# ViT tower on one core: gated product kept in the up projection's PSUM bank, and another order of steps

## Chip, core, metric

The program runs on one core of a Trainium2 chip. The metric is the device time of one execution in microseconds. The engines are TensorE (PE in rows; PEld are its weight loads), VectorE (DVE), ScalarE (ACT), GpSimd (POOL) and SyncE (SP), which only issues DMAs here.

## What is computed

128 images pass through one tower block: patch embedding and softmax attention, then linear attention, then a feed-forward part with 16 routed experts (4 chosen per token) and two shared ones.

```python
tokens = concat(cls, patches @ W_map.T + b_map) + pos
x = layernorm_over_image(tokens) * ln_w + ln_b            # q, k, v of each of 12 heads from x
h = tokens + softmax(q @ k.T / 4) @ v
h = h + (gelu(q2) @ gelu(k2.T @ v2 / 4)) @ w_proj + b_proj      # from layernorm(h)
x = layernorm(h)
c = routing weights of the 16 experts (4 of them not zero)
hid = silu(x @ Wg + bg) * (x @ Wu + bu)                   # every expert, and the shared ones
out = h + sum over experts of c * (hid @ Wd + bd) + shared
```

## The kernel before

Images go in 64 pairs, image `a` and image `b` of a pair; a token block is 100 partitions, two blocks per image. The program is one fixed list of steps per turn, `ORDER_OF_STEPS` (line 98), and `walk` on every engine goes through the same list, 68 turns long, and issues that engine's part of each step. `a.S1/0` is step S1 of image a, part 0. Each step has a number of turns by which it lags (`pairs_back`), so that one turn works on several pairs at once. Each engine is in order; semaphores tie them together.

Steps that the text names: EM and EM_END (patch embedding, 18 matmuls each), Q, K, V (projections; V is line 1247), S1 (scores for the row maximum, line 1263, read by VectorE's `row_max`, line 974), MT (turns the maxima, which a DMA then spreads), S2 (scores again, less the maximum, line 1289, read by ScalarE's exponent, line 719), PV, OT (attention output), KV, LQ, KVT, GW, Y (linear attention), XT2, XT3 (transposes), LN2S, LN3S (VectorE's statistics, lines 996 and 999), RT, ROUTE, CT (router), DT (last transposes). S1 and S2 take two PSUM banks of a ring of four, every other attention step takes one; a step waits until the reader of the bank's last tenant is done. S1 and S2 use a part of the 128 rows of the array at a time (`tile_position=(lo, 0)`, 48 or 64 rows).

The feed-forward hidden dimension is cut into 14 units `u` of up to 128 rows, 394 tokens wide. On TensorE, G/u writes the gate projection into `bank_g`, U/u the up projection into `bank_u` (both line 1179, five matmuls), DN/u multiplies a finished unit into `bank_d` (lines 1453 to 1457). There is one `bank_g` and one `bank_u`. Around them, for unit u:

- ScalarE: `th = tanh(bank_g / 2 + bias / 2)` (line 830).
- VectorE at list place U/u: `ga = (bank_g + bias) * cs` (`gated`, lines 1128 and 1132; `cs` holds routing weights).
- VectorE at list place G/(u+1): `hidden`: the product `(bank_u + bias) * ga` (line 1147, semaphore `upped`), then the last step `(th + 1) * product` (line 1151, semaphore `hidden`).
- ScalarE rounds the result to f16 (line 846) and GpSimd subtracts to get the rest (line 639), at place SPLIT/u.

`ga` is two tiles of SBUF, and `ub` is another name for them, so line 1147 writes over its own input and line 1151 does so again:

```python
ub = ga
...
nc.vector.scalar_tensor_tensor(out=ub[u % 2][0:n, 0:FT], in0=bank_u[0:n, 0:FT], ...
nc.vector.scalar_tensor_tensor(out=ub[u % 2][0:n, 0:FT], in0=th[u % 2][0:n, 0:FT], ...
```

G/(u+1) waits for `gated` of unit u, U/(u+1) for `upped` of unit u (`ffn_value`, line 1435).

GpSimd also makes the f16 rests of the patches (line 606), and of other tensors, reading SBUF each time.

Of the kernel before, what the change touches and what calls it, by code (L numbers as in the profile page):

```python
# [97 lines left out]
ORDER_OF_STEPS = """
    b.OT/1 CB/0 a.Q/0 a.Q/1 a.Q/2 SPLIT/0 CB/1 b.LN2S CB/2 DN/13 SPLIT/1 U/2 CB/3 b.EM b.EM_END a.XS
    a.DT a.K/0 CB/4 a.K/1 G/3 CB/5 a.K/2 CB/6 b.MEAN b.LN2A DN/0 a.KV/1 SPLIT/2 U/3 b.VAR a.V G/4 CB/7  # L100
    a.LQ a.S1/0 b.DT SPLIT/3 U/4 a.S1/1 a.KVT b.XT2 G/5 SPLIT/4 CB/8 a.S1/2 U/5 b.KV/0 a.KVM b.KV/1 b.N1
    a.S1/3 G/6 b.LQ a.S1/4 U/6 b.XT SPLIT/5 b.XT/1 DN/1 G/7 a.S1/5 a.GW b.Q/0 U/7 SPLIT/6 b.Q/1 b.Q/2
    DN/2 DN/3 b.K/0 b.K/1 b.KVT G/8 a.MT b.K/2 b.KVM b.V U/8 b.S1/0 DN/4 b.XS SPLIT/7 b.S1/1 CB/9 G/9
    b.GW a.Y a.S2/0 U/9 DN/5 DN/6 SPLIT/8 a.LN3S CB/10 a.S2/1 a.S2/2 G/10 b.S1/2 DN/7 a.S2/3 U/10 CB/11
    a.S2/4 SPLIT/9 b.S1/3 G/11 a.S2/5 b.Y U/11 SPLIT/10 a.LN3A b.S1/4 b.LN3S a.PV/0 a.PV/1 a.PV/2 G/12
    b.S1/5 U/12 SPLIT/11 a.OT/0 a.OT/1 b.MT b.LN3A a.EM G/13 a.XT3 a.LN2S U/13 a.EM_END b.XT3 HL DN/8
    SPLIT/12 b.S2/0 a.MEAN RT DN/9 ROUTE/0 b.S2/1 ROUTE/1 b.S2/2 G/0 DN/10 b.S2/3 a.VAR a.LN2A DN/11
    SPLIT/13 U/0 b.S2/4 b.S2/5 DN/12 G/1 a.N1 ROUTE/2 ROUTE/3 U/1 a.XT2 b.PV/0 b.PV/1 b.PV/2 a.KV/0 a.XT
    b.OT/0 a.XT/1 CT G/2
"""  # L110


# [63 lines left out]


def vit_tower(nc, x, w_patch, pos, tok_add, ln_w, ln_b, w_split, bq, bk, bv, w_proj, b_proj,
# [19 lines left out]
    with ctx:  # L198
# [664 lines left out]
        def _(dve):  # L863
# [38 lines left out]
            for rows, m, j0 in bias_rows:  # L902
                copies = rows[96:128, :].rearrange("p (x e) -> p x e", x=6)
                for copy in (1, 2):
# [234 lines left out]
            def hidden_last(j, a, k):
                hidden(j, UNITS - 1)  # L1140

            def hidden(j, u):
# [12 lines left out]
            def result(j, a, k):
                dve.wait_ge(sem["DT"][a], nth("DT", j))
                if later(j):
# [8 lines left out]
                          ROUTE=route, CT=gates_out, G=hidden_before, U=gated, HL=hidden_last, DT=result))  # L1166

        @block.tensor
        def _(pe):
# [436 lines left out]
```

## Time and profile before

| | us |
|---|---|
| median of 3 runs (4991.75 to 4995.75) | 4995.67 |
| the profiled execution's own time | 4991.83 |
| its span | 4990.0 |
| TensorE busy | 4810.1 (96%) |
| VectorE busy | 4333.3 (87%) |
| ScalarE busy | 3681.1 (74%) |
| GpSimd busy | 2795.9 (56%) |

The span is the time from the first to the last instruction of the program. A matmul's row gives its start and a modelled end; matmuls overlap in the pipeline, so the distance from one start to the next is what a matmul costs TensorE. For VectorE too, the next instruction may start shortly before the row of the one before it ends. Idle time of an engine is put down to the instruction whose semaphore ended it.

### The profile page before, as it was taken

The numbers are of one execution on the slowest core, as the hardware profiler recorded it, in microseconds if no ns is written. First come the engines' busy times: TensorE is split into PE (matmuls) and PEld (weight loads), VectorE is DVE, ScalarE is ACT, GpSimd is POOL, SyncE is SP. The second block draws the span as 40 slices with busy tenths as digits, with TensorE's granted clock in tenths as the row PEclk, the third lists the DMA queues.
The fourth block names the chain that finished last, engine by engine and source line by source line (L and its number), as shares of the span: only waits on it lengthen the run. The fifth ranks groups of instructions, "written<-read, shape, count | busy, mean of one in ns | idle before, by whom it ended". The sixth has DMA issues, their size and how long they took to land.

```text
span 4990.0 us, 133115 instructions
## 1 busy us (share of the span) xinstructions
PE 4810.1 (96%) x46464; PEld 3290.4 (66%) x46464; DVE 4333.3 (87%) x9213; ACT 3681.1 (74%) x7425; POOL 2795.9 (56%) x4068
## 2 busy tenths in 40 slices
PE   1899999999999999999999999999999999999998
PEld 1566666666666666666666666666666666666665
DVE  5689889888888889889889889889888898888886
ACT  1677777777777777777777777777777777777774
POOL 1455555655655555555555555555555555555554
PEclk8899999999999999999999999999999999999999
DMA  2112112112112112111111111121121121121111
GB/s 89 36 44 65 54 45 66 52 47 66 50 49 66 50 50 63 51 51 57 54 53 56 51 59 56 50 59 56 50 59 56 48 61 56 46 64 55 44 46 48
DMA packets 240408, 272.07 MB, mean 55 GB/s; under 512 B 33153, under 2 KB 232584, under 8 KB 239496
## 3 DMA queue, kind: packets, MB, share of 16 engines
q1 hardware_dynamic: 239752, 263.57, 18.0%
q8 instruction: 382, 6.26, 0.5%
q14 instruction: 274, 2.24, 0.1%
HBM read 241.56 MB, written 21.27 MB: 53 GB/s over the span
## 4 chain that ended last, share of the span: by engine, by line
PE 89%; DVE 6%; issue 4%; DMA 1%; ACT 0%; SPq 0%; POOLq 0%; POOL 0%; DVEq 0%; ACTq 0%
PE bank_g L1179 15%; PE bank_u L1179 14%; PE ring L1179 7%; PE ring L1305 6%; PE ring L1263 5%; PE ring L1289 4%; PE bank_d L1453 3%; PE bank_d L1457 3%; PE bank_d L1456 3%; PE bank_d L1455 3%; PE bank_d L1454 3%; PE ring L1214 3%; PE ring L1192 2%; PE ring L1194 2%; PE ring L1193 2%
## 5 line engine op out<-in xcount | busy, mean ns | idle before, releaser
L639 POOL TENSOR_TENSOR hid<-ga,hid 128x394 f16<-128x394 f32 (+1 forms) x896 | 849.5, 948 | 667.0 <-ACT hid L846 553.2
L974 DVE TENSOR_REDUCE mx<-ring 100x4 f16<-100x788 f32 x768 | 751.1, 978 | 217.7 <-PE ring L1263 206.9
L1151 DVE SCALAR_TENSOR_TENSOR ga<-th,ga 128x394 f32<-128x394 f32 (+1 forms) x896 | 842.7, 940 | 30.7
L719 ACT ACTIVATE probs<-ring 100x800 f32<-100x800 f32 x768 | 620.6, 834 | 182.3 <-PE ring L1289 177.8
L1179 PE MATMUL bank_g<-xp,w_high 128*128 128x394 f16 x2688 | 745.1, 331 | 9.6 <-DVE ga L1128 8.6
L1179 PE MATMUL bank_u<-xp,w_high 128*128 128x394 f16 x2688 | 744.1, 331 | 0.8 <-DVE ga L1147 0.8
L830 ACT ACTIVATE th<-bank_g,half_gbias 128x394 f32<-128x394 f32 (+1 forms) x896 | 527.7, 589 | 237.8 <-PE bank_g L1179 228.4
L1179 PE MATMUL bank_g<-xp,w_low 128*128 128x394 f16 x1792 | 591.4, 330 | 0.0
L1179 PE MATMUL bank_u<-xp,w_low 128*128 128x394 f16 x1792 | 591.2, 330 | 0.0
L1147 DVE SCALAR_TENSOR_TENSOR ga<-bank_u,ubias,ga 128x394 f32<-128x394 f32 (+1 forms) x896 | 552.9, 617 | 39.7 <-PE bank_u L1179 28.6
L1128 DVE SCALAR_TENSOR_TENSOR ga<-bank_g,gbias,cs 128x394 f32<-128x394 f32 x768 | 474.0, 617 | 39.6 <-ACT th L830 26.1
L846 ACT ACTIVATE hid<-ga 128x394 f16<-128x394 f32 (+1 forms) x896 | 473.1, 528 | 28.8 <-DVE ga L1151 28.8
L1192 PE MATMUL ring<-wp_high,x 128*100 128x192 f16 x1536 | 380.1, 247 | 84.9 <-POOL x L606 84.2
L606 POOL TENSOR_TENSOR x<-xin,x 128x1200 f16<-128x1200 f32 x128 | 315.8, 2467 | 146.1 <-ACT x L798 136.1
L1194 PE MATMUL ring<-wp_high,x 128*100 128x192 f16 x1536 | 379.2, 247 | 0.0
L1193 PE MATMUL ring<-wp_low,x 128*100 128x192 f16 x1536 | 379.2, 247 | 0.0
L1179 PEld LDWEIGHTS bank_g<-xp,w_high 128*128 128x128 f16 x2688 | 222.9, 99 | 157.0 <-issue 19.7
L1179 PEld LDWEIGHTS bank_u<-xp,w_high 128*128 128x128 f16 x2688 | 228.0, 99 | 140.1 <-DVE ga L1147 1.6
L572 POOL TENSOR_TENSOR h<-tok,ms 100x192 f32<-100x192 f32 x256 | 152.2, 594 | 282.6 <-DVE ms L990 252.0
L701 ACT ACTIVATE ks<-ring 128x400 f16<-128x400 f32 x384 | 178.7, 500 | 168.4 <-PE ring L1235 168.3
L1453 PE MATMUL bank_d<-hid,wd 128*128 128x394 f16 (+1 forms) x896 | 297.6, 332 | 0.0
L1457 PE MATMUL bank_d<-hid,wd 128*128 128x394 f16 (+1 forms) x896 | 295.9, 330 | 0.0
(225 smaller groups left out, 13156.1 us busy)
## 6 DMA issues: line engine op xcount, KB each, us to landing
xin<-in_x SPq DMA_DIRECT2D x128, 600.0 KB, 4.6
cs<-gates_turned SPq DMA_DIRECT2D x512, 147.8 KB, 3.0
cs<-gates_turned SPq DMA_DIRECT2D x512, 98.5 KB, 3.1
cs<-gates_turned SPq DMA_DIRECT2D x512, 49.2 KB, 2.7
out<-res SPq DMA_DIRECT2D x64, 300.0 KB
qs<-mxt SPq DMA_DIRECT2D x256, 2.3 KB
probs<-in_w_split SPq DMA_DIRECT2D x1, 1728.0 KB, 8.8
gates_turned<-ct SPq DMA_DIRECT2D x64, 24.6 KB, 1.5
```

The source lines that it names most:

```text
L639: nc.gpsimd.tensor_tensor(hid[0:n, u % HID_SLOTS, 1, 0:FT], ub[u % 2][0:n, 0:FT], hid[0:n, u % HID_SLOTS, 0, 0:FT], ALU.subtract).then_inc ...
L719: nc.scalar.activation(probs[0:TR, 2 * j:2 * j + 2, :, :].rearrange("p h t n -> p h (t n)"), ring_both(("S2", a, j))[0:TR, :, 0:2 * TC], A ...
L830: nc.scalar.activation(th[u % 2][0:n, 0:FT], bank_g[0:n, 0:FT], ACT.Tanh, scale=0.5, bias=half_gbias[0:n, m:m + 1]).then_inc(pair_sem["tan ...
L846: nc.scalar.activation(hid[0:n, u % HID_SLOTS, 0, 0:FT], ub[u % 2][0:n, 0:FT], ACT.Copy).then_inc(pair_sem["hidden_high"], 1)
L974: nc.vector.tensor_reduce(mx[a][:, :, 2 * j:2 * j + 2].rearrange("p t y -> p y t"), ring_both(("S1", a, j))[0:TR, :, 0:2 * TC].rearrange(" ...
L1128: nc.vector.scalar_tensor_tensor(out=ga[u % 2][0:n, 0:FT], in0=bank_g[0:n, 0:FT], scalar=gbias[0:n, m:m + 1], in1=cs[(u - SHARED_UNITS) % ...
L1147: nc.vector.scalar_tensor_tensor(out=ub[u % 2][0:n, 0:FT], in0=bank_u[0:n, 0:FT], scalar=ubias[0:n, m:m + 1], in1=ga[u % 2][0:n, 0:FT], op ...
L1151: nc.vector.scalar_tensor_tensor(out=ub[u % 2][0:n, 0:FT], in0=th[u % 2][0:n, 0:FT], scalar=1.0, in1=ub[u % 2][0:n, 0:FT], op0=ALU.add, op ...
L1179: last = mm(dst, stationary(blk, w, row), moving(blk, w, row), start=n == 0, stop=n == 4)
L1192: mm(dst, high, wp_high[:, c, :], start=c == 0, stop=False)
L1193: mm(dst, high, wp_low[:, c, :], start=False, stop=False)
L1194: last = mm(dst, low, wp_high[:, c, :], start=False, stop=c == CIN - 1)
```

## The change

The product of line 1147 is written back into `bank_u` in place of `ga`, and line 1151 reads it from there, so its two inputs are `th` in SBUF and `bank_u` in PSUM; its output is the `ga` tile as before. `bank_u` is now in use until line 1151 is done, so U/(u+1) waits for `hidden` of unit u in place of `upped`. The list of steps is another one (the same steps, also GpSimd's and the DMAs' places), and a rule is added that SPLIT/u comes behind SPLIT/(u-1). No instruction is added or removed in a turn. The largest lag of a step goes from 4 turns to 3.

```diff
-    b.OT/1 CB/0 a.Q/0 a.Q/1 a.Q/2 SPLIT/0 CB/1 b.LN2S CB/2 DN/13 SPLIT/1 U/2 CB/3 b.EM b.EM_END a.XS
-    a.DT a.K/0 CB/4 a.K/1 G/3 CB/5 a.K/2 CB/6 b.MEAN b.LN2A DN/0 a.KV/1 SPLIT/2 U/3 b.VAR a.V G/4 CB/7
...
-    b.GW a.Y a.S2/0 U/9 DN/5 DN/6 SPLIT/8 a.LN3S CB/10 a.S2/1 a.S2/2 G/10 b.S1/2 DN/7 a.S2/3 U/10 CB/11
-    a.S2/4 SPLIT/9 b.S1/3 G/11 a.S2/5 b.Y U/11 SPLIT/10 a.LN3A b.S1/4 b.LN3S a.PV/0 a.PV/1 a.PV/2 G/12
...
+    CB/8 b.K/2 DN/3 b.GW b.V G/9 b.S1/0 a.S2/0 DN/4 SPLIT/8 U/9 b.XS a.Y b.Y G/10 a.S2/1 CB/9 b.S1/1
+    a.XS DN/5 U/10 b.S1/2 SPLIT/9 a.S2/2 a.LN3S DN/6 a.S2/3 G/11 b.S1/3 SPLIT/10 a.S2/4 DN/7 U/11 a.S2/5
+    CB/10 b.S1/4 a.LN3A G/12 b.LN3S a.PV/0 a.PV/1 a.PV/2 SPLIT/11 b.LN3A U/12 CB/11 b.S1/5 a.OT/0 G/13
...
+    SPLIT/0 b.EM a.K/0 SPLIT/1 DN/13 b.EM_END a.K/1 a.K/2 CB/1 U/2 a.KV/0 CB/2 a.KV/1 b.LN2S a.V b.MEAN
+    G/3 SPLIT/2 a.S1/0 CB/3 a.S1/1 DN/0 U/3 CB/4 b.LN2A b.VAR a.LQ CB/5 b.DT G/4 a.DT SPLIT/3 a.KVT CB/6
...
-        return [("G", a + 1, 0) if a < UNITS - 1 else ("HL", 0, 0)]
+        return [("G", a + 1, 0) if a < UNITS - 1 else ("HL", 0, 0)] + ([("SPLIT", a - 1, 0)] if a else [])
...
-                nc.vector.scalar_tensor_tensor(out=ub[u % 2][0:n, 0:FT], in0=bank_u[0:n, 0:FT],
+                nc.vector.scalar_tensor_tensor(out=bank_u[0:n, 0:FT], in0=bank_u[0:n, 0:FT],
                                                scalar=ubias[0:n, m:m + 1], in1=ga[u % 2][0:n, 0:FT],
...
                 nc.vector.scalar_tensor_tensor(out=ub[u % 2][0:n, 0:FT], in0=th[u % 2][0:n, 0:FT], scalar=1.0,
-                                               in1=ub[u % 2][0:n, 0:FT], op0=ALU.add, op1=ALU.mult
+                                               in1=bank_u[0:n, 0:FT], op0=ALU.add, op1=ALU.mult
...
                 if u >= 1:
-                    pe.wait_ge(pair_sem["upped"], nth("upped", j, u - 1))
+                    pe.wait_ge(pair_sem["hidden"], nth("hidden", j, u - 1))
                 elif later(j):
-                    pe.wait_ge(pair_sem["upped"], nth("upped", j - 1, UNITS - 1))
+                    pe.wait_ge(pair_sem["hidden"], nth("hidden", j - 1, UNITS - 1))
```

TensorE between G/10 and G/11, before (line 1263 is an S1 step of four matmuls, line 1289 an S2 step; `x3` is three more of the same):

```order
L1263 MATMUL ring<-ks,qs 100x197 [waits probs_0,k_made_1,q_made_1]
L1263 MATMUL ring<-ks,qs 100x197 x3
L1453 MATMUL bank_d<-hid,wd 128x394 [waits hidden_low]
L1454 MATMUL bank_d<-hid,wd 128x394
L1455 MATMUL bank_d<-hid,wd 128x394
L1456 MATMUL bank_d<-hid,wd 128x394
L1457 MATMUL bank_d<-hid,wd 128x394
L1289 MATMUL ring<-qs,ks 100x200 [waits probs_0,max_spread_0]
L1289 MATMUL ring<-qs,ks 100x200 x3
L1179 MATMUL bank_u<-xp,w_high 128x394 [waits upped]
L1179 MATMUL bank_u<-xp,w_high 128x394
L1179 MATMUL bank_u<-xp,w_low 128x394
```

TensorE between U/10 and G/11, with the change:

```order
L1263 MATMUL ring<-ks,qs 100x197 [waits probs_0,k_made_1,q_made_1]
L1263 MATMUL ring<-ks,qs 100x197 x3
L1289 MATMUL ring<-qs,ks 100x200 [waits row_max_1,max_spread_0]
L1289 MATMUL ring<-qs,ks 100x200 x3
L1453 MATMUL bank_d<-hid,wd 128x394 [waits hidden_low]
L1454 MATMUL bank_d<-hid,wd 128x394
L1455 MATMUL bank_d<-hid,wd 128x394
L1456 MATMUL bank_d<-hid,wd 128x394
L1457 MATMUL bank_d<-hid,wd 128x394
L1289 MATMUL ring<-qs,ks 100x200 [waits row_max_1,max_spread_0]
L1289 MATMUL ring<-qs,ks 100x200 x3
L1179 MATMUL bank_g<-xp,w_high 128x394 [waits gated]
```

The scores steps stood one by one between units, and now S1 and S2 stand next to each other; U/10 itself, just ahead of the second piece, waits for `hidden`.

VectorE ahead of the value projection a.V, before (lines 934 and 937 are EM_END's token sums, line 969 the K steps, 1147 and 1151 `hidden` of unit 2):

```order
L937 TENSOR_REDUCE rsum<-tok 100x2 [waits tokens_1]
L1160 TENSOR_TENSOR res<-ring,h_0_0 100x384 [waits stored,DT_0]
L969 SCALAR_TENSOR_TENSOR ks<-ks,low_rows,ring 128x400 [waits k_high_0] x2
L1147 SCALAR_TENSOR_TENSOR ga<-bank_u,ubias,ga 128x394 [waits gated,U]
L1151 SCALAR_TENSOR_TENSOR ga<-th,ga 128x394 [waits upped]
L969 SCALAR_TENSOR_TENSOR ks<-ks,low_rows,ring 128x400 [waits k_high_0]
L1128 SCALAR_TENSOR_TENSOR ga<-bank_g,gbias,cs 128x394 [waits gates_spread1,hidden_low,tanh]
```

VectorE in the same place, with the change:

```order
L962 SCALAR_TENSOR_TENSOR qs<-qs,low_rows,ring 128x400 [waits q_high_0]
L1147 SCALAR_TENSOR_TENSOR bank_u<-bank_u,ubias,ga 64x394 [waits gated,U]
L1151 SCALAR_TENSOR_TENSOR ga<-th,bank_u 64x394 [waits upped]
L962 SCALAR_TENSOR_TENSOR qs<-qs,low_rows,ring 128x400 [waits q_high_0] x2
L969 SCALAR_TENSOR_TENSOR ks<-ks,low_rows,ring 128x400 [waits k_high_0]
L934 TENSOR_TENSOR tok<-ring,table 100x384 [waits h1_1,EM_1]
L937 TENSOR_REDUCE rsum<-tok 100x2 [waits tokens_1]
L969 SCALAR_TENSOR_TENSOR ks<-ks,low_rows,ring 128x400 [waits k_high_0] x2
L1128 SCALAR_TENSOR_TENSOR ga<-bank_g,gbias,cs 128x394 [waits gates_spread0,hidden_low,tanh]
```

`hidden` of unit 2 stood between the second and third K step; now no `hidden` stands there, the nearest ahead (of unit 1) comes before the second Q step.

## Rows read from the trace of the kernel before

**Rows 1.** The page: span and busy time of each engine

```profile
span 4990.0 us, 133115 instructions
PE 4810.1 (96%) x46464; PEld 3290.4 (66%) x46464; DVE 4333.3 (87%) x9213; ACT 3681.1 (74%) x7425; POOL 2795.9 (56%) x4068
```

**Rows 2.** Windows, 500 to 4500 us: length, then busy us (instructions) by engine

```profile
500.00:4500.00 4000.00, 3964.97 (x38584) 2719.03 (x38582) 3562.33 (x7545) 3051.05 (x6163) 2315.95 (x3351) 1.00 0.19 55
```

**Rows 3.** Waits of TensorE, 500 to 4500 us: total us, times, longest

```profile
PE ring L1247 <- DVE ks L969: 32.0, 50, 0.9
PE bank_g L1179 <- DVE ga L1128: 1.6, 3, 0.7
```

**Rows 4.** Timeline of TensorE around the value projection: start, length, engine, line, idle before

```profile
986.50 0.70 PE L1247 MATMUL ring<-wv,xt 128*100 128x32 f16 x12 [0.64 <-DVE ks L969]
...
2492.23 0.70 PE L1247 MATMUL ring<-wv,xt 128*100 128x32 f16 x12 [0.64 <-DVE ks L969]
...
4600.08 0.70 PE L1247 MATMUL ring<-wv,xt 128*100 128x32 f16 x12 [0.63 <-DVE ks L969]
```

**Rows 5.** Timeline of VectorE in the same stretch

```profile
2489.84 1.70 DVE L1151 SCALAR_TENSOR_TENSOR ga<-th,ga 128x394 f32<-128x394 f32 x1
2491.47 0.62 DVE L969 SCALAR_TENSOR_TENSOR ks<-ks,low_rows,ring 128x400 f16<-128x400 f16 x1
```

**Rows 6.** Timeline of GpSimd in the same stretch and some 27 us later

```profile
2488.65 2.47 POOL L606 TENSOR_TENSOR x<-xin,x 128x1200 f16<-128x1200 f32 x1 [0.16 <-issue]
...
2516.13 2.47 POOL L606 TENSOR_TENSOR x<-xin,x 128x1200 f16<-128x1200 f32 x1 [0.80 <-ACT x L798]
```

**Rows 7.** Timeline of VectorE in that later stretch

```profile
2517.37 0.62 DVE L1147 SCALAR_TENSOR_TENSOR ga<-bank_u,ubias,ga 128x394 f32<-128x394 f32 x1
2518.03 0.99 DVE L1151 SCALAR_TENSOR_TENSOR ga<-th,ga 128x394 f32<-128x394 f32 x1
...
2519.41 0.54 DVE L1015 TENSOR_TENSOR h<-ring,h1b 100x384 f32<-100x384 f32 x1
2519.91 0.63 DVE L1128 SCALAR_TENSOR_TENSOR ga<-bank_g,gbias,cs 128x394 f32<-128x394 f32 x1
...
2521.26 0.60 DVE L1147 SCALAR_TENSOR_TENSOR ga<-bank_u,ubias,ga 128x394 f32<-128x394 f32 x1
2521.89 0.57 DVE L1151 SCALAR_TENSOR_TENSOR ga<-th,ga 128x394 f32<-128x394 f32 x1
...
2526.03 0.98 DVE L974 TENSOR_REDUCE mx<-ring 100x4 f16<-100x788 f32 x1 [1.15 <-PE ring L1263]
2526.92 0.62 DVE L1147 SCALAR_TENSOR_TENSOR ga<-bank_u,ubias,ga 128x394 f32<-128x394 f32 x1
```

**Rows 8.** The last step's group: count, busy us, mean ns, idle before

```profile
L1151 DVE SCALAR_TENSOR_TENSOR ga<-th,ga 128x394 f32<-128x394 f32 x832 | 759.3, 913 | 28.5
```

**Rows 9.** One line each: L1151 and L1147, ns min/median/max

```profile
L1151 DVE SCALAR_TENSOR_TENSOR ga<-th,ga x896: 569/978/2172, 215.4 to 4979.7; 128x394 f32<-128x394 f32 x167, 64x394 f32<-64x394 f32 x13
...
L1147 DVE SCALAR_TENSOR_TENSOR ga<-bank_u,ubias,ga x896: 595/620/630, 214.7 to 4979.1; 128x394 f32<-128x394 f32 x167, 64x394 f32<-64x394 f32 x13
```

**Rows 10.** Timeline of TensorE: two scores steps together, then one alone

```profile
2521.28 0.33 PE L1457 MATMUL bank_d<-hid,wd 128*128 128x394 f16 x1
2521.53 0.55 PE L1289 MATMUL ring<-qs,ks 64*100 64x200 f16 x8
2522.01 0.51 PE L1179 MATMUL bank_g<-xp,w_high 128*128 128x394 f16 x2
...
2523.26 0.34 PE L1453 MATMUL bank_d<-hid,wd 128*128 128x394 f16 x1
...
2523.93 0.33 PE L1457 MATMUL bank_d<-hid,wd 128*128 128x394 f16 x1
2524.19 0.37 PE L1289 MATMUL ring<-qs,ks 64*100 64x200 f16 x4
2524.50 0.51 PE L1179 MATMUL bank_u<-xp,w_high 128*128 128x394 f16 x2
```

More of the change, by code:

```diff
@@ L98 @@
 ORDER_OF_STEPS = """
-    b.OT/1 CB/0 a.Q/0 a.Q/1 a.Q/2 SPLIT/0 CB/1 b.LN2S CB/2 DN/13 SPLIT/1 U/2 CB/3 b.EM b.EM_END a.XS
-    a.DT a.K/0 CB/4 a.K/1 G/3 CB/5 a.K/2 CB/6 b.MEAN b.LN2A DN/0 a.KV/1 SPLIT/2 U/3 b.VAR a.V G/4 CB/7
-    a.LQ a.S1/0 b.DT SPLIT/3 U/4 a.S1/1 a.KVT b.XT2 G/5 SPLIT/4 CB/8 a.S1/2 U/5 b.KV/0 a.KVM b.KV/1 b.N1
-    a.S1/3 G/6 b.LQ a.S1/4 U/6 b.XT SPLIT/5 b.XT/1 DN/1 G/7 a.S1/5 a.GW b.Q/0 U/7 SPLIT/6 b.Q/1 b.Q/2
-    DN/2 DN/3 b.K/0 b.K/1 b.KVT G/8 a.MT b.K/2 b.KVM b.V U/8 b.S1/0 DN/4 b.XS SPLIT/7 b.S1/1 CB/9 G/9
-    b.GW a.Y a.S2/0 U/9 DN/5 DN/6 SPLIT/8 a.LN3S CB/10 a.S2/1 a.S2/2 G/10 b.S1/2 DN/7 a.S2/3 U/10 CB/11
-    a.S2/4 SPLIT/9 b.S1/3 G/11 a.S2/5 b.Y U/11 SPLIT/10 a.LN3A b.S1/4 b.LN3S a.PV/0 a.PV/1 a.PV/2 G/12
[L106 to L109, printed above, removed]
+    CB/8 b.K/2 DN/3 b.GW b.V G/9 b.S1/0 a.S2/0 DN/4 SPLIT/8 U/9 b.XS a.Y b.Y G/10 a.S2/1 CB/9 b.S1/1
+    a.XS DN/5 U/10 b.S1/2 SPLIT/9 a.S2/2 a.LN3S DN/6 a.S2/3 G/11 b.S1/3 SPLIT/10 a.S2/4 DN/7 U/11 a.S2/5
+    CB/10 b.S1/4 a.LN3A G/12 b.LN3S a.PV/0 a.PV/1 a.PV/2 SPLIT/11 b.LN3A U/12 CB/11 b.S1/5 a.OT/0 G/13
+    a.XT3 b.MT a.OT/1 SPLIT/12 a.EM U/13 HL a.EM_END b.XT3 b.S2/0 DN/8 a.MEAN a.LN2S RT ROUTE/0 b.S2/1
+    G/0 DN/9 a.VAR U/0 a.LN2A b.S2/2 b.S2/3 DN/10 G/1 ROUTE/1 b.S2/4 b.S2/5 SPLIT/13 a.N1 DN/11 ROUTE/2
+    U/1 a.XT2 b.PV/0 ROUTE/3 b.PV/1 b.PV/2 DN/12 a.XT b.OT/0 a.XT/1 CT b.OT/1 CB/0 a.Q/0 G/2 a.Q/1 a.Q/2
+    SPLIT/0 b.EM a.K/0 SPLIT/1 DN/13 b.EM_END a.K/1 a.K/2 CB/1 U/2 a.KV/0 CB/2 a.KV/1 b.LN2S a.V b.MEAN
+    G/3 SPLIT/2 a.S1/0 CB/3 a.S1/1 DN/0 U/3 CB/4 b.LN2A b.VAR a.LQ CB/5 b.DT G/4 a.DT SPLIT/3 a.KVT CB/6
+    U/4 b.XT2 G/5 b.N1 SPLIT/4 a.S1/2 a.KVM b.KV/0 U/5 b.KV/1 G/6 a.S1/3 b.XT b.XT/1 SPLIT/5 U/6 a.S1/4
+    b.LQ G/7 a.S1/5 b.Q/0 DN/1 b.Q/1 U/7 b.Q/2 a.MT CB/7 SPLIT/6 b.KVT G/8 b.K/0 a.GW b.KVM b.K/1 DN/2
+    U/8 SPLIT/7
 """
```

## Prediction

> **What bounds the kernel now.** I read the busy times first [rows 1]: TensorE 96% of the span, VectorE 87%. That points to TensorE but does not say whether it waits, so I took 4000 us from the middle [rows 2]: TensorE is busy 3964.97 us of them, with the granted clock at 1.00 (the upper level, 2.4 GHz), and idle 35 us. The view of waits for the same stretch [rows 3] says where: 32.0 us, 50 times, ahead of the value projection (line 1247), released by VectorE's K step (line 969); the next wait is 1.6 us. So TensorE is the bound, with one wait per turn. The timeline shows it in three turns [rows 4]: 0.64 us each time. It also gives the period: from 986.50 to 4600.08 us lie 48 turns, 75.28 us each. A turn is 74.64 us of matmuls in this order plus 0.64 us of waiting. What is to be gained must come out of one of the two; VectorE's load by itself is worth nothing.
>
> **What causes the wait.** VectorE's queue ahead of it [rows 5]: the last step of unit 2 (line 1151) takes 1.70 us, and only then the third K step runs, 2491.47 to 2492.09, and the value projection, which needs its PSUM bank, starts at 2492.23. Line 1151 takes 569 ns at best, 978 at the median, 2172 at worst, where line 1147 stays between 595 and 630 [rows 9]. GpSimd's timeline explains it [rows 6]: line 606 reads SBUF from 2488.65 to 2491.12, and line 1151 ends at 2491.54, 0.42 us after it. It happens again 27 us later: line 606 ends at 2518.60, line 1151 at 2519.02 [rows 6, 7]. Line 1147, with one input in PSUM, starts at 2517.37 under the same GpSimd instruction and takes its usual 0.62 us [rows 7]. So the instruction with both tensor inputs in SBUF stands still until GpSimd is done, and the one with one of them in PSUM doesn't.
>
> **Part 1, the product in PSUM.** No instruction is added. Line 1147 writes PSUM in place of SBUF: no row shows a VectorE product written there; I take no change, with the bound of 0.1 us per instruction from the spread between the 569 ns of one kind and 620 of the other [rows 9], twice. Line 1151 gets the form of two inputs of which one is PSUM. The nearest rows are line 1147 (620) and the K step (0.62 us, first input SBUF, second PSUM) [rows 5, 9]; I take 0.62 us in place of the mean 0.913 [rows 8]. That is 0.29 us by 14 units, 4.1 us of VectorE's time in a turn. Bounds: 0.57 and 0.913. On the path it takes 1.08 us (1.70 less 0.62) out of the queue ahead of the value projection, more than the 0.64 us waited.
>
> The Trainium skill speaks against this part: "VectorE: DVE Perf Modes", The TRN2 errata, gives a VectorE instruction 58 cycles beside its elements from SBUF and 120 from PSUM. By that the last step would get 65 ns longer, 0.9 us of VectorE's time in a turn, as an estimate from the page. The trace agrees on the size between undisturbed instructions (569 against 620 [rows 9]), and the page's rule leaves out the standstill behind GpSimd, which is six times that on average.
>
> The edit also adds a wait. `bank_u` is now held until line 1151 is done: U/(u+1) starts later by up to line 1151's length, 14 times a turn. Behind it on TensorE's queue stands everything. In the old order this would cost; whether it does in the new one is a matter of the distances, below.
>
> **Part 2, the order, on TensorE.** The cost of a step hangs on its neighbours. A plain feed-forward matmul costs 0.167 us (2523.26 to 2523.93 is four), a unit of five 0.84. A scores step uses part of the array's rows. Alone between units [rows 10] it starts 0.26 us after the last matmul's start, 0.09 more than 0.167, and takes 0.31 up to the next step: 0.40 us. Two together start 0.25 us after it and take 0.48: 0.56 us. Each pair of neighbours saves 2 x 0.40 - 0.56 = 0.24 us. Of the 24 scores steps, the list before has 4 places where two are neighbours on TensorE (a.S2/1 a.S2/2; a.S2/4 b.S1/3; b.S2/1 b.S2/2; b.S2/4 b.S2/5). The new one has 8 (b.S1/0 a.S2/0; a.S2/1 b.S1/1; b.S1/2 a.S2/2; b.S1/3 a.S2/4; a.S2/5 b.S1/4; b.S2/2 b.S2/3; b.S2/4 b.S2/5; a.S1/0 a.S1/1); CB, SPLIT and ROUTE between them are not TensorE's. Four more by 0.24 is 0.96 us less per turn.
>
> **Part 2, the waits.** At the value projection the second K step is the bank's last tenant now, and no `hidden` is left between the K steps; from the end of EM_END VectorE needs 1.1 us for the token sums and 0.6 for the K step, TensorE two K steps, U/2 and two KV steps, some 2.8 us. That wait is gone: 0.64 us. Does another appear? The densest stretch for VectorE is G/10 to G/12. TensorE from G/10's start, without waits: first pair 0.93, DN/5 1.41, U/10 2.25, second pair 3.18, DN/6 3.66, a.S2/3 4.59, G/11 4.90, third pair 5.83, DN/7 6.31, U/11 7.15, fourth pair 8.08, G/12 8.56. VectorE's rows for the same work [rows 7]: Y's output 0.50, `hidden` 0.63 + 0.57, row maximum 0.89, gated and statistics together 1.35. So from 0.05: `hidden` of unit 9 ends at 1.75, 0.50 ahead of U/10; row maximum 2.64; gated 3.2; the next row maximum from 3.5 to 4.35; statistics 5.2; `hidden` of unit 10 at 6.4, 0.8 ahead of U/11; row maximum and gated 7.8, 0.75 ahead of G/12. It fits. Two places with under 0.3 us in the same reckoning are U/5 to G/6 and U/7 to G/8. GpSimd's and the DMAs' steps moved too; the maxima of image b must be spread in some 4.4 us now. The whole of TensorE's idle time outside the one wait is 3 us in 4000 now [rows 2, 3], so such chains were met before, and I price them at nothing, with 0.3 us a turn as the bound on that side.
>
> **The sum.** (0.96 + 0.64) us by 61 full turns (the first and last turns hold few steps and are bound by chains of waits; the chain of a pair from embedding to output covers about 3.4 turns in both lists) is 97.6 us. Span 4990.0 - 97.6 = 4892.4, the profiled execution 1.8 above it: 4894.2. The median of the runs stands 3.8 us above the profiled execution (4995.67 against 4991.83); the forecast is rounded up between the two: **4896 us**.
>
> **The rivals.**
> 1. *Part of it comes back as waits for VectorE* (0.3 to 1.3 us a turn). For it: 14 new, longer waits on `hidden`, VectorE still at 86% of a 73.7 us turn, margins under 0.3 us at two places. Against: the ledger above. Time: 4896 + 18 to 79, 4914 to 4975.
> 2. *`bank_u` becomes the bound, slower.* Every U waits for the end of line 1151, 14 times; the full price is 14 x 0.66 = 9.2 us a turn, and it decides from 1.60 us a turn, 0.11 a unit. At 0.2 a unit (2.8 us) the turn is 1.2 us longer than before, 4995 + 74 = 5070 us. For it: the single bank, and what moved with it; against: the distance of 0.5 and 0.8 us above.
> 3. *The last step is not shortened* (it still stands behind GpSimd for `th`, the input left in SBUF). Then VectorE keeps 4.1 us more a turn, an instruction of 1.7 us in place of 0.6 breaks the 0.50 us ahead of U/10 by 0.6, and up to all of 1.60 is lost: 4915 to 4994. Against: the K step, whose first input is SBUF too, stays at 0.62. The Trainium skill ("SBUF — State Buffer", Who interferes with whom) says that only a second SBUF input goes through what GpSimd uses; no row has this very form.
>
> **How the numbers follow.** Forecast (4884 to 4915) 0.62, rival 1 0.22, rival 2 0.06, rival 3 0.06, and 0.04 for below 4884 (a shorter filling with three turns of lag in place of four). The range 4882 to 4955 leaves out rival 2, most of rival 3 and the end of rival 1. A measurement tells 0.2%, 10 us, from no change; faster by more holds the forecast, rival 1 and half of rival 3: 0.89; within it 0.05; slower 0.06.
>
> **What would show it.** Right: line 1151's median at 600 to 630 ns and maximum under 700; no wait of line 1247; TensorE's sum of waits still a few us; period 73.7 us; eight rows of scores steps as x8. Wrong: waits of `bank_u` or `bank_g` for lines 1151 or 1128 of over 0.3 us a turn (rivals 1, 2), line 1151 over 800 ns (rival 3), or a pair of an S1 and an S2 step not at 0.48 us.

## The result, and the profile after

The changed kernel takes 4948.85 us, the median of three runs (4944.98 to 4957.40), against 4995.67 before: a ratio of 0.9917 with a 95% interval of 0.9901 to 0.9934. That is 47 us less, where 100 were forecast. The profiled execution is the slowest of the three, 4957.40 us, with a span of 4955.6.

The page's busy times, which answer to [rows 1]:

```profile
span 4955.6 us, 133301 instructions
PE 4748.9 (96%) x46464; PEld 3332.6 (67%) x46464; DVE 4026.4 (81%) x9213; ACT 3712.0 (75%) x7425; POOL 2703.9 (55%) x4068
```

The windows view from 500 to 4500 us, which answers to [rows 2]:

```profile
500.00:4500.00 4000.00, 3940.67 (x38881) 2773.21 (x38879) 3326.01 (x7617) 3101.73 (x6212) 2254.85 (x3374) 1.00 0.20 55
```

TensorE has 61 us less of matmuls in the whole span (4810.1 to 4748.9), but in the 4000 us it now idles 59 us where it idled 35. VectorE has 307 us less to do. The waits of TensorE in the same 4000 us, which answer to [rows 3] (total us, times, longest):

```profile
PE bank_g L1179 <- DVE ga L1128: 55.5, 52, 2.7
PE ring L1289 <- DMA qs<-mxt: 0.4, 1, 0.4
```

The page's groups of the edit's two lines and of line 1128, which makes `gated` from bank_g (busy us, mean ns, idle before), for [rows 8, 9]:

```profile
L1147 DVE SCALAR_TENSOR_TENSOR bank_u<-bank_u,ubias,ga 128x394 f32<-128x394 f32 (+1 forms) x896 | 559.5, 624 | 67.8 <-PE bank_u L1179 53.2
...
L1128 DVE SCALAR_TENSOR_TENSOR ga<-bank_g,gbias,cs 128x394 f32<-128x394 f32 x768 | 475.3, 619 | 124.9 <-DMA cs<-gates_turned 112.7
L1151 DVE SCALAR_TENSOR_TENSOR ga<-th,bank_u 128x394 f32<-128x394 f32 (+1 forms) x896 | 506.6, 565 | 30.9
```

The reader is to see three things. The value projection's wait (line 1247) is gone. Line 1151 takes 565 ns on average in place of 913, and line 1147 624. And there is one new wait, about once a turn, as large as 2.7 us: the gate projection waits in bank_g for line 1128, and line 1128 itself idled 112.7 us for the DMA that spreads the routing weights (`cs`). In the records that wait is always ahead of G/12: the time from the start of b.S1/4, the step ahead of it, to the start of G/12 is 1456 ns on average over 45 turns (529 to 3041), where 268 is what the step takes without a wait.

Two kinds of step that the list gives to SyncE matter here. XS is the load of the next image, 600 KB, which waits until GpSimd's line 606 is done with the present one. CB/k is the spread of the routing weights of unit k+2 into a `cs` tile, 197 KB in two DMAs. How the wait comes about is in the timelines of one turn, one of the four with the longest waits. SyncE's queue (issues of DMAs, in order):

```profile
2499.18 0.60 SPq L467 DMA_DIRECT2D xin<-in_x  x1
2499.82 1.10 SPq L496 DMA_DIRECT2D cs<-gates_turned  x2
2502.07 0.58 SPq L467 DMA_DIRECT2D xin<-in_x  x1
2502.69 2.78 SPq L496 DMA_DIRECT2D cs<-gates_turned  x4
```

GpSimd, then VectorE, then TensorE in the same turn:

```profile
2496.69 2.47 POOL L606 TENSOR_TENSOR x<-xin,x 128x1200 f16<-128x1200 f32 x1 [0.16 <-ACT x L798]
2499.57 2.46 POOL L606 TENSOR_TENSOR x<-xin,x 128x1200 f16<-128x1200 f32 x1 [0.42 <-ACT x L798]
```

```profile
2497.39 0.57 DVE L1151 SCALAR_TENSOR_TENSOR ga<-th,bank_u 128x394 f32<-128x394 f32 x1
...
2506.58 0.63 DVE L1128 SCALAR_TENSOR_TENSOR ga<-bank_g,gbias,cs 128x394 f32<-128x394 f32 x1 [3.13 <-DMA cs<-gates_turned]
```

```profile
2504.27 0.37 PE L1289 MATMUL ring<-qs,ks 64*100 64x200 f16 x4
2504.48 0.34 PE L1263 MATMUL ring<-ks,qs 48*100 48x197 f16 x4
2507.27 0.56 PE L1179 MATMUL bank_g<-xp,w_high 128*128 128x394 f16 x2 [2.45 <-DVE ga L1128]
2507.62 0.54 PE L1179 MATMUL bank_g<-xp,w_low 128*128 128x394 f16 x1
2507.95 0.54 PE L1179 MATMUL bank_g<-xp,w_high 128*128 128x394 f16 x1
2508.28 0.54 PE L1179 MATMUL bank_g<-xp,w_low 128*128 128x394 f16 x1
```

SyncE reaches b.XS and waits for GpSimd's line 606, which ends at 2499.16. Only then does it issue b's image load, and behind it CB/9, the weights of unit 11, at 2499.82; a's load follows at 2502.07. Line 1128 of unit 11 starts at 2506.58, when its weights have landed. Two image loads stand 2.9 us apart in one queue with CB/9 between them; in the list before they were 27 us apart, and CB/9 followed one of them. Over 48 turns the second half of CB/9 lands 4.0 us at the median and 6.2 at most after its issue, and line 1128 starts 0.12 us behind the landing every time; in the kernel before it started 4.1 us behind it or more. The landing itself did not get slower at the median: CB/9 took 4.0 us in the kernel before too (4.8 at most). What fell is the distance from the issue of the second half to its reader, from 8.9 us on average to 2.5, the latter being what it would be if line 1128 started as far behind U/11's start as it does in loads_late below. Line 1151, in the first VectorE row, takes 0.57 us while line 606 works, where [rows 5] has 1.70.

### The profile page after: what moved, and what is told of

It reads as the page before. It is cut to its first block, busy times and chain, and to the rows that moved or that the text cites. A ratio compares the mean times of both kernels' runs of the same rounds, so it can differ in the third digit from the quotient of the medians.

```text
span 4955.6 us, 133301 instructions
## 1 busy us (share of the span) xinstructions
PE 4748.9 (96%) x46464; PEld 3332.6 (67%) x46464; DVE 4026.4 (81%) x9213; ACT 3712.0 (75%) x7425; POOL 2703.9 (55%) x4068
## 3 DMA queue, kind: packets, MB, share of 16 engines
q14 instruction: 274, 2.24, 0.1%
## 4 chain that ended last, share of the span: by engine, by line
PE 77%; DMA 5%; issue 4%; POOLq 4%; DVE 3%; SPq 2%; ACT 1%; POOL 0%; DVEq 0%; ACTq 0%
PE bank_g L1179 12%; PE bank_u L1179 12%; PE ring L1179 8%; PE ring L1305 6%; DMA cs<-gates_turned 5%; POOLq L604 4%; PE bank_d L1453 3%; PE ring L1214 3%; PE ring L1235 3%; PE ring L1263 3%; PE ring L1192 2%; PE ring L1194 2%; PE ring L1193 2%; PE ring L1361 2%; PE bank_d L1457 2%
## 5 line engine op out<-in xcount | busy, mean ns | idle before, releaser
L639 POOL TENSOR_TENSOR hid<-ga,hid 128x394 f16<-128x394 f32 (+1 forms) x896 | 837.5, 935 | 918.9 <-ACT hid L846 833.6
L1147 DVE SCALAR_TENSOR_TENSOR bank_u<-bank_u,ubias,ga 128x394 f32<-128x394 f32 (+1 forms) x896 | 559.5, 624 | 67.8 <-PE bank_u L1179 53.2
L1128 DVE SCALAR_TENSOR_TENSOR ga<-bank_g,gbias,cs 128x394 f32<-128x394 f32 x768 | 475.3, 619 | 124.9 <-DMA cs<-gates_turned 112.7
L1151 DVE SCALAR_TENSOR_TENSOR ga<-th,bank_u 128x394 f32<-128x394 f32 (+1 forms) x896 | 506.6, 565 | 30.9
L1179 PEld LDWEIGHTS bank_u<-xp,w_high 128*128 128x128 f16 x2688 | 251.1, 100 | 152.0 <-issue 21.0
L1453 PE MATMUL bank_d<-hid,wd 128*128 128x394 f16 (+1 forms) x896 | 302.0, 337 | 0.0
L1305 PE MATMUL ring<-probs,vp 100*32 100x200 f32 (+1 forms) x6144 | 298.9, 343 | 0.4 <-ACT probs L719 0.4
L1457 PE MATMUL bank_d<-hid,wd 128*128 128x394 f16 (+1 forms) x896 | 295.9, 330 | 0.0
L1456 PE MATMUL bank_d<-hid,wd 128*128 128x394 f16 (+1 forms) x896 | 295.8, 330 | 0.0
```

Source lines behind the costliest of these rows:

```text
L639: nc.gpsimd.tensor_tensor(hid[0:n, u % HID_SLOTS, 1, 0:FT], ub[u % 2][0:n, 0:FT], hid[0:n, u % HID_SLOTS, 0, 0:FT], ALU.subtract).then_inc ...
L1128: nc.vector.scalar_tensor_tensor(out=ga[u % 2][0:n, 0:FT], in0=bank_g[0:n, 0:FT], scalar=gbias[0:n, m:m + 1], in1=cs[(u - SHARED_UNITS) % ...
L1147: nc.vector.scalar_tensor_tensor(out=bank_u[0:n, 0:FT], in0=bank_u[0:n, 0:FT], scalar=ubias[0:n, m:m + 1], in1=ga[u % 2][0:n, 0:FT], op0=A ...
L1179: last = mm(dst, stationary(blk, w, row), moving(blk, w, row), start=n == 0, stop=n == 4)
L1305: last = mm(ring_bank(step)[32 * y:32 * y + 32, 0:TC], vp[a][0:n, t, h, :], probs[0:n, h, t, :], start=t == 0, stop=t == 1, tile_position= ...
```

## The experiments

The measures are medians against runs of the kernel before on the same chip (4990, 4992 and 4990 us in the three sets). loads_late, gates_first, short_loads and gate_last change SyncE's part of the changed kernel alone. Where code was put in ahead of them, line numbers are higher by 3 to 5: lines 1132, 1151 and 1155 of such kernels are 1128, 1147 and 1151 of the change. "Start to start" is the time from one TensorE step's first matmul to the next one's, from the records, the mean of 45 turns.

### Is the new wait the missing half? loads_late

```diff
+            loads = [("XS", 1, 0), ("XS", 0, 0)]
+            sp_steps = [s for s in steps if s not in loads]
+            n = sp_steps.index(("MT", 1, 0)) + 1
+            sp_steps[n:n] = loads
-            walk(dict(MT=spread_max, XS=load_next, ...))
+            walk(dict(MT=spread_max, XS=load_next, ...), sp_steps)
```

> The changed kernel, except that SyncE issues the two image loads (steps b.XS and a.XS) after the row-max spread b.MT instead of among the spreads of the routing weights CB/9 and CB/10; nothing is left out, and all other engines keep the new order. Theory A (the missing half of the gain is the wait of the gate projection of unit 12 for L1128, whose weights CB/9 are issued late behind b.XS and land slowly beside the loads): the wait of L1179 for L1128, 55.5 us in the 4000 us windows, goes; a turn is 73.6 us instead of 74.85; time 4885 to 4900. Theory B (bank_u's longer hold or VectorE's margin is the loss, and the wait for L1128 is only where it shows): the wait moves to another place, the time stays at 4935 to 4955.

Measured: 4885.42 us, ratio 0.9791 (0.9775 to 0.9808). The only wait of TensorE in the 4000 us, and then the windows row:

```profile
PE ring L1293 <- DMA qs<-mxt: 0.4, 1, 0.4
```

```profile
500.00:4500.00 4000.00, 3996.21 (x39544) 2817.85 (x39542) 3381.04 (x7747) 3146.14 (x6321) 2297.85 (x3430) 1.00 0.19 56
```

Two entries moved on one queue are worth 63 us. TensorE is busy 3996 of 4000 us, and a turn is 73.48 us start to start, against 74.84 in the change and 75.28 before. Theory B falls: no wait appears elsewhere.

### Place in the queue, or traffic? gates_first and short_loads

```diff
+            ahead = [("CB", None, 9), ("CB", None, 10)]
+            sp_steps = [s for s in steps if s not in ahead]
+            n = sp_steps.index(("XS", 1, 0))
+            sp_steps[n:n] = ahead
```

> The changed kernel, except that SyncE issues CB/9 and CB/10 ahead of b.XS; the loads keep their place and time. Nothing is left out. Theory A1 (position in the queue: CB/9 is ready early and stands behind a wait for GpSimd's L606): as with the loads late, 4885 to 4900, the spreads landing 10 us or more before L1128. Theory A2 (the loads take the DMA engines, whatever the order, and would slow something else such as CB/11 or the row-max spreads): a wait of 0.3 us a turn or more stays for one of these, 4905 or more.

Measured: 4887.63 us, ratio 0.9793 (0.9778 to 0.9807). CB/9 lands 9.4 us ahead of its use on average. CB/11, which stays behind both loads, lands 3.65 us after its issue at the median but 5.2 us ahead of its use. A1 holds; A2's wait doesn't appear. CB/10 was moved together with CB/9. In the change it lands 4.8 us after its issue at the median, where its reader, without the wait at unit 11, would come 4.3 us after it. Whether moving CB/9 alone would have been enough was not run.

```diff
-                sp.dma_start(xin[a][:, :, :], x[i + 1][:, :, a, :])
+                sp.dma_start(xin[a][0:8, :, :], x[i + 1][0:8, :, a, :])
```

> The changed kernel with its order of SyncE as it is, but the image loads inside the loop bring 8 of 128 partitions, so most of each next image is left out (37.5 KB instead of 600 KB a load). CB/9 is still issued only after b.XS's wait. If the load's traffic is a needed part of the delay, CB/9 lands 2.9 us after its issue instead of 4.0 to 6.2 and the wait for L1128 falls from 1.1 us a turn to under 0.2 (4885 to 4905). If the place in the queue alone makes the wait, it stays above 0.7 us a turn (4925 or more).

The kernel leaves out 120 of the 128 partitions of each image load. Measured: 4891.04 us, ratio 0.9800 (0.9785 to 0.9814); the wait is down to 2.0 us in 4000:

```profile
PE bank_g L1179 <- DVE ga L1128: 2.0, 4, 0.8
```

CB/9 is issued as late as in the change, but lands 2.6 us after its issue at the median in place of 4.0. So it takes both: the late issue behind line 606's end eats the margin, and the loads' traffic overdraws it. Taking either away all but ends the wait. Without the traffic there is still next to no margin: line 1128 starts 0.1 to 0.6 us behind the landing.

### The suspected wait made longer: gate_last

CB/9 is put behind a.XS on SyncE.

```diff
+            sp_steps = [s for s in steps if s != ("CB", None, 9)]
+            n = sp_steps.index(("XS", 0, 0)) + 1
+            sp_steps.insert(n, ("CB", None, 9))
```

> The changed kernel, except that SyncE issues CB/9 behind both image loads: the suspected wait is made longer. Nothing is left out. CB/9 is then issued 2.9 us later, behind two loads instead of one, so G/12 waits 2.9 us a turn more than the 1.1 us of the change: 4949 plus 61 times 2.9 is 5126. In the trace of the change the matmuls behind the waits above 2.1 us ran at half the spacing of the others (granted clock 0.74 in 6.5 us), 1.4 to 2.2 us more each time. If that belongs to every long wait, it comes on top: 5210 to 5260. If it was an accident of those turns, 5110 to 5140.

Measured: 5206.54 us, ratio 1.0432 (1.0415 to 1.0450). TensorE's timeline around one wait, and the windows view of the wait, the 4.7 us behind it and the stretch that follows (length, busy, granted clock, DMA share, GB/s):

```profile
2553.03 0.33 PE L1266 MATMUL ring<-ks,qs 48*100 48x197 f16 x4
2556.54 0.53 PE L1182 MATMUL bank_g<-xp,w_high 128*128 128x394 f16 x2 [3.17 <-DVE ga L1131]
2556.88 0.51 PE L1182 MATMUL bank_g<-xp,w_low 128*128 128x394 f16 x1
2557.19 0.54 PE L1182 MATMUL bank_g<-xp,w_high 128*128 128x394 f16 x1
...
2561.27 0.51 PE L1182 MATMUL bank_u<-xp,w_high 128*128 128x394 f16 x2
2561.62 0.33 PE L1182 MATMUL bank_u<-xp,w_low 128*128 128x394 f16 x1
2561.78 0.33 PE L1182 MATMUL bank_u<-xp,w_high 128*128 128x394 f16 x1
```

```profile
2553.50:2556.40 2.90, 0.00 (x0) 1.00 0.93 283
2556.50:2561.20 4.70, 4.66 (x53) 0.64 0.01 4
2561.20:2600.00 38.80, 38.80 (x405) 1.00 0.10 34
```

While TensorE stands, the DMA engines are busy 93% of the time at 283 GB/s: these are the two loads and the spread. Behind the wait the matmuls start 0.33 us apart in place of 0.167: the granted clock is 0.64 over a stretch that begins at the lower of the two levels (1.2 GHz) and ends at the upper one. That came in 44 of 45 turns. In the turn of the change shown above it is the same: 0.33 us apart behind the wait. The time from S1/4's start to G/12's is 3.97 us, 2.5 more than in the change, not 2.9, and the slow matmuls behind it cost 1.7 us a turn. So the higher of the two expectations is missed by 3.5 us, the wait having grown less than taken, and the lower one by 66: the slow clock comes with these long waits.

### What is the edit worth, and what the order? edit_alone and order_alone

edit_alone is the change with the old list of steps:

```diff
-                nc.vector.scalar_tensor_tensor(out=ub[u % 2][0:n, 0:FT], in0=bank_u[0:n, 0:FT],
+                nc.vector.scalar_tensor_tensor(out=bank_u[0:n, 0:FT], in0=bank_u[0:n, 0:FT],
...
-                                               in1=ub[u % 2][0:n, 0:FT], op0=ALU.add, op1=ALU.mult
+                                               in1=bank_u[0:n, 0:FT], op0=ALU.add, op1=ALU.mult
...
-                    pe.wait_ge(pair_sem["upped"], nth("upped", j, u - 1))
+                    pe.wait_ge(pair_sem["hidden"], nth("hidden", j, u - 1))
```

> The kernel before with its old order of steps, and the edit alone: product written into bank_u, read there by L1151, U waiting for hidden. Nothing is left out. My theory: L1151 falls from 0.91 to 0.57 us mean, the value projection's wait of 0.64 us a turn goes (39 us), and the U steps that come close behind their product in the old order (units 8, 2, 5, 10: 226, 514, 475, 479 ns after it) now wait for hidden, 0.3 to 0.9 us a turn: between 4975 and 5010, so the edit alone is about no change. Rival (the edit is what brings the gain): 4950 to 4960, like the whole change.

Measured: 5020.01 us, ratio 1.0062 (1.0047 to 1.0077): slower by 30 us, more than I expected. VectorE and TensorE at U/8 of one turn:

```profile
2602.41 0.63 DVE L1147 SCALAR_TENSOR_TENSOR bank_u<-bank_u,ubias,ga 128x394 f32<-128x394 f32 x1
2603.07 0.57 DVE L1151 SCALAR_TENSOR_TENSOR ga<-th,bank_u 128x394 f32<-128x394 f32 x1
```

```profile
2602.72 0.69 PE L1247 MATMUL ring<-wv,xt 128*100 128x32 f16 x12
2603.70 0.51 PE L1179 MATMUL bank_u<-xp,w_high 128*128 128x394 f16 x2 [0.28 <-DVE ga L1151]
```

Start to start, the value projection's wait of 0.76 us is gone. In its place U/3, U/6, U/8 and U/11 start 0.06 us behind line 1151's end in every turn, later by 0.15, 0.19, 0.44 and 0.18 us than before, and 0.22 us appear around the K steps of image a, which were not traced. Of the four units that I named, only 8 is among them. The new wait of the edit is real: in the old order it costs 0.96 us a turn, more than the 0.76 that the shorter instruction brings.

order_alone is loads_late with the three pieces of the diff above undone. The rule on SPLIT is undone as well in it and kept in edit_alone; it changes no step's lag in either list.

> The new order of steps with the image loads late on SyncE (as in loads_late), and the code of the kernel before in the feed-forward: the product written into SBUF, read there, U waiting for upped alone. Nothing is left out. This isolates what the edit is worth under the new order. Theory A: L1151 is back at 0.6 to 1.0 us (it stands behind GpSimd when that works), VectorE is busy some 3.5 us a turn more, and one or two chains close to TensorE give waits of 0.1 to 0.6 us a turn: 4890 to 4925. Rival (the order alone gives everything, the edit nothing): within 5 us of 4885.

Measured: 4989.98 us, ratio 0.9998 (0.9989 to 1.0008): no change, and 105 us above loads_late. I had expected 4890 to 4925. The waits of TensorE, then one of them on VectorE, GpSimd and TensorE:

```profile
PE ring L1293 <- DVE mx L978: 54.5, 53, 1.3
PE ring L1267 <- DVE mx L978: 12.1, 53, 0.2
```

```profile
2594.91 2.20 DVE L1155 SCALAR_TENSOR_TENSOR ga<-th,ga 128x394 f32<-128x394 f32 x1
2597.03 0.97 DVE L978 TENSOR_REDUCE mx<-ring 100x4 f16<-100x788 f32 x1
```

```profile
2594.21 2.47 POOL L610 TENSOR_TENSOR x<-xin,x 128x1200 f16<-128x1200 f32 x1 [0.16 <-ACT x L802]
```

```profile
2596.75 0.37 PE L1267 MATMUL ring<-ks,qs 48*100 48x197 f16 x4
2598.14 0.38 PE L1293 MATMUL ring<-qs,ks 64*100 64x200 f16 x4 [1.02 <-DVE mx L978]
```

The last step of unit 9 has both inputs in SBUF again and stands behind GpSimd until 2597.1; the row maximum behind it comes late, and a.S2/2, which needs its PSUM banks, waits. loads_late has the same place, with 0.57 for 2.20:

```profile
2540.37 2.46 POOL L610 TENSOR_TENSOR x<-xin,x 128x1200 f16<-128x1200 f32 x1 [0.16 <-ACT x L802]
```

```profile
2541.07 0.57 DVE L1155 SCALAR_TENSOR_TENSOR ga<-th,bank_u 128x394 f32<-128x394 f32 x1
2541.55 0.98 DVE L978 TENSOR_REDUCE mx<-ring 100x4 f16<-100x788 f32 x1
```

Start to start order_alone loses 1.71 us a turn against loads_late, 1.19 of it at a.S2/2, 0.30 at a.S1/4 (the second row of waits), 0.13 at G/6 and 0.08 in the two steps behind a.S2/2. The four corners, as ratios to before: old order and old code 1; edit alone 1.0062; order alone 0.9998; both 0.9791, the two with the new order with the loads late on SyncE. Neither part is worth anything by itself.

### Is it GpSimd's instruction? order_alone_short_low and before_short_low

```diff
-                nc.gpsimd.tensor_tensor(x16[a][:, 1, :, :], xin[a][:, :, :], x16[a][:, 0, :, :], ALU.subtract
+                nc.gpsimd.tensor_tensor(x16[a][:, 1, :, 0:16 if i else TC], xin[a][:, :, 0:16 if i else TC],
+                                        x16[a][:, 0, :, 0:16 if i else TC], ALU.subtract
```

> order_alone (new order, old code, loads late) with GpSimd's L610 cut from 200 columns to 16 in every turn but the first, so that the low halves of the patches are mostly those of the first images and the instruction takes about 0.3 us instead of 2.47. Theory A: the wait of a.S2/2 for the row maximum (1.19 us a turn) comes from L1155 standing behind L610 (2.20 us); with L610 short L1155 takes under 1 us there and the wait is gone: 4990 minus 61 times 1.2 is 4917, down to 4895 if the smaller waits go with it. Rival (VectorE has too much to do in that stretch, wherever GpSimd stands): above 4960.

Both kernels leave out the low halves of most patches. Measured: 4915.39 us, ratio 0.9847 (0.9830 to 0.9863). The wait of 1.19 us at a.S2/2 is gone, the one of 0.30 at a.S1/4 has stayed. So has 0.13 at G/6; neither was traced further. The rival, too much work for VectorE in that stretch, falls.

> The kernel before with GpSimd's L606 cut in the same way (low halves of most patches left out after the first turn). Theory A: the wait of the value projection (0.76 us a turn between VAR b and V a in the records) is L1151 of unit 2 behind L606, and goes: 4991 minus 46 is 4945. Rival (unit 2's chain is late for another reason): above 4980.

Measured: 4949.00 us, ratio 0.9915 (0.9900 to 0.9930). From the start of b.VAR, the step ahead of the value projection, to its own start it is 295 ns in every turn in place of 1058. So the wait of [rows 3] was this instruction's doing, as the prediction had read it from one pair of rows.

### The neighbours: pairs_broken and pair_added

```diff
-    b.S2/2 b.S2/3 DN/10 G/1 ... a.S1/0 CB/3 a.S1/1 DN/0
+    b.S2/2 DN/10 b.S2/3 G/1 ... a.S1/0 DN/0 CB/3 a.S1/1
```

> loads_late with two pairs of neighbouring scores steps broken in the order of steps: DN/10 is put between b.S2/2 and b.S2/3, and DN/0 between a.S1/0 and a.S1/1. Nothing is left out. My term: 0.24 us for each neighbour, so 0.48 us a turn, 29 us: 4910 to 4918. Rival (neighbours are free, and the shorter turn comes from elsewhere): 4883 to 4890.

Measured: 4912.66 us, ratio 0.9845 (0.9830 to 0.9860), 27 us above loads_late. A turn is 73.96 us, 0.47 longer for two pairs: 0.236 us each.

```diff
-    a.S2/3 G/11 b.S1/3 SPLIT/10 a.S2/4
+    G/11 a.S2/3 b.S1/3 SPLIT/10 a.S2/4
```

> loads_late with G/11 put ahead of a.S2/3, so that a.S2/3, b.S1/3 and a.S2/4 stand together. Nothing is left out. The rows of loads_late around it add to 2.52 us, with the values that the same neighbours take elsewhere 2.19 us: 0.33 us a turn less, 20 us: 4863 to 4870. Rival: G/11 then comes too close behind the gated product of unit 10, or the exponents of a.S2/3 come late, and a wait takes it back: 4880 or more.

Measured: 4939.03 us, ratio 0.9898 (0.9883 to 0.9913): 54 us slower than loads_late, a miss. TensorE:

```profile
2571.19 0.37 PE L1293 MATMUL ring<-qs,ks 64*100 64x200 f16 x4
2571.41 0.34 PE L1267 MATMUL ring<-ks,qs 48*100 48x197 f16 x4
2572.76 0.37 PE L1293 MATMUL ring<-qs,ks 64*100 64x200 f16 x4 [1.02 <-ACT probs L723]
```

and ScalarE, whose exponents empty the banks:

```profile
2571.79 0.83 ACT L723 ACTIVATE probs<-ring 100x800 f32<-100x800 f32 x1
```

The ring has four banks and a scores step takes two. A third neighbour needs the banks of the first, so it waits for the whole 0.83 us of exponents between them: 1.15 us start to start. At this place two in a row are the most that the ring bears.

### A better place for the patch steps? patches_elsewhere

I took that last wait for ScalarE's patch copy (line 802) at first, which the timeline above speaks against, and moved the patch steps in pair_added, with the loads on SyncE behind CB/6.

```diff
-    U/9 b.XS a.Y b.Y ... b.S1/1 a.XS DN/5 ... a.KV/0 CB/2 a.KV/1 b.LN2S a.V b.MEAN
+    U/9 a.Y b.Y ... b.S1/1 DN/5 ... a.KV/0 CB/2 a.XS a.KV/1 b.LN2S a.V b.XS b.MEAN
```

> pair_added with both patch steps a.XS and b.XS (ScalarE's L802 and GpSimd's L610) moved from the stretch of units 9 to 11 to around a.KV/1 and a.V, where ScalarE is half idle, and the loads on SyncE behind CB/6. Nothing is left out. In pair_added a.S2/4 waited 1.15 us a turn for the exponents, which stood behind L802. If that is the cause, the wait goes and the triple of scores steps gives its 0.33 us a turn: 4863 to 4870. Rival: the exponents are late by themselves (table load and exponents of three steps together): 4890 or more, or the moved steps hold up the K steps or the key-value copy, 4875 or more.

Measured: 5152.28 us, ratio 1.0323 (1.0308 to 1.0338). The waits of TensorE:

```profile
PE bank_g L1183 <- DVE ga L1132: 54.7, 51, 1.4
PE ring L1293 <- ACT probs L723: 53.2, 52, 1.0
PE ring L1267 <- ACT nmean L667: 42.7, 51, 0.8
PE bank_u L1183 <- DVE ga L1155: 41.4, 50, 0.9
```

The wait for the exponents is what it was in pair_added (53.2 and 54.2 us), so line 802 had no part in it. Three new waits, each in nearly every turn, show that a stretch where ScalarE is half idle is not one where its chains have room. Which of the two moved instructions makes each of the three was not separated.

## Why the prediction was wrong

- **What bounds the kernel, and the cause of the wait:** right. before_short_low removes the wait by shortening line 606 alone. Its price was a little more than the idle time of [rows 4]: 0.76 us start to start in place of 0.64.
- **Part 1:** right in kind, the size better than taken: line 1151 has 565 ns where I took 620, its longest 568 ns; line 1147 went from a median of 620 to 626. With its second input in PSUM line 1151 takes 565 ns on average, against 569 at best with both in SBUF [rows 9]. By the two fixed costs in the Trainium skill ("VectorE: DVE Perf Modes", The TRN2 errata) it would be 65 ns longer than from SBUF, as an estimate; the trace does not bear this out for a second input. Rival 3 is out: no last step with an input in PSUM took over 569 ns in any run. That agrees with the Trainium skill ("SBUF — State Buffer", Who interferes with whom), by which a VectorE instruction with two SBUF inputs contends with a GpSimd instruction that reads SBUF, and one with at most one SBUF input, outside the two-port modes, does not. order_alone, where the last step has both inputs in SBUF, shows what rival 3 would have been like: 1.71 us a turn lost, where it was given up to 1.60.
- **The added wait:** it exists (edit_alone, 0.96 us a turn), and the new order has room for it: in loads_late no U starts less than 0.34 us behind line 1151's end. Rival 2 is out for the new order.
- **Part 2, on TensorE:** right. A pair was priced at 0.24 and measured 0.236. The form of the rows was told wrongly: a pair of an S1 and an S2 step shows as two x4 rows 0.2 us apart, not as one x8. A turn without the new wait was forecast at 73.68 us and is 73.48; 0.12 of the 0.20 is the value projection's wait, priced at 0.64 where it cost 0.76, and the rest was not traced.
- **The step that failed** is the last of "Part 2, the waits": "GpSimd's and the DMAs' steps moved too [...] I price them at nothing, with 0.3 us a turn as the bound". The reason given was that TensorE idled only 3 us elsewhere before, so such chains "were met before". That tells of the old list. In the new one b.XS is the entry ahead of CB/9 on SyncE and a.XS the one behind it. The margin that had been 4.1 us or more was gone, and it cost 1.19 us of wait and 0.17 us of slow clock a turn: 1.36, which is 73.48 to 74.84. Over all turns of the profiled execution the wait is 64 us and the slow clock 7.5, together the 71 us between it (4957.40) and that of loads_late (4886.15). The ledger followed VectorE's work from G/10 to G/12 and had line 1128 of unit 11 ready 0.75 us early; it never asked for that line's third operand. The transfer that I did name, the maxima of image b, costs 0.01 us a turn in loads_late (374 ns start to start, 360 at best).
- **The rivals:** the time landed in rival 1's band, and its sign (a wait of bank_g for line 1128 of over 0.3 us a turn) is there. Its reason is not: VectorE was idle at that moment, waiting for a DMA. Without the step that failed the forecast of 4896 would have been 11 us too high, by loads_late. The 105.6 us between the profiled executions of the kernel before and of loads_late build up nearly evenly: 5.5 at G/12 of turn 5 (turns counted from 0), 109.1 at G/12 of turn 62, of which the emptying turns give back 3.5.
- **Slips in the working:** the standstill behind GpSimd is 0.913 less 0.569, five times the 65 ns and not six; the chances for a faster time, that for below 4884 included, add to 0.91, not 0.89. Neither moves the forecast.
- **What is and isn't shown:** that the late issue and the loads' traffic together make the wait is shown by taking each away. How the 197 KB of a spread (128 rows of 394 values, in two DMAs) and the 600 KB of a load share the DMA engines is not.

## What to carry to other kernels

When a list of steps is rewritten, walk every queue that issues DMAs along the new list: for each transfer note what wait stands ahead of it, when it is issued, what large transfer is in flight, and when its reader wants it (here the landing stayed at 4.0 us, and the distance to the reader went from 8.9 to 2.5); "there were no waits there before" is a statement about the old list. Test an edit and a new order in all four corners, since here each alone gave nothing or less and the two together 2.1%. And measure an instruction where another engine works on SBUF, not only by its best time. The same edit was worth 105 us in the new order and minus 30 in the old one.

## What the runs showed of the hardware that I had not expected

- A stall of TensorE costs more than its length. In gate_last G/12 starts 3.4 to 5.1 us behind S1/4's start (3.1 to 4.8 of it idle). In 44 of 45 turns the matmuls behind it ran, up to 3 to 6 us from G/12's start, for the most part at half the rate (1.2 in place of 2.4 GHz; the granted clock 0.64 over the 4.7 us shown): 1.7 us a turn more. In the change it was 4 of 45 turns, those with 2.19, 2.65, 2.79 and 3.04 us; one of 2.24 us had none of it, nor had any below 2.19.
- A VectorE instruction with two tensor inputs of which one is in PSUM never stood behind GpSimd: line 1151 took 568 ns at most in 896, where the same with both in SBUF reached 2172 (2489 in order_alone). This held with the PSUM operand as the second input as well as the first: line 1147 took 637 at most.
- The second half of CB/9 lands, at the median, 2.6 us after its issue beside loads cut to 37.5 KB and 2.9 us with the loads moved away. Beside one image load it takes 4.0 us (4.8 at most, the kernel before), beside two 4.0 as well, but 6.2 at most (the change).
